# Cross-attention on eight cores: six matmuls on zeros behind the key projection, the first maxima ahead of the look at the mask

## The chip, the cores and the metric

The kernel runs on the 8 NeuronCores of one Trainium2 chip. Each core takes 4 of the 32 batch items and works alone; nothing is exchanged. A core has TensorE (in the rows PE for its matmuls, PEld for its weight loads), VectorE (DVE), ScalarE (ACT), GpSimd (POOL) and SyncE (SP), which issues all DMAs here. The engines run their own instruction lists and meet at semaphores. The metric is the device time in microseconds of the slowest core, as the median of several runs.

## The reference

Per batch item (256 queries, 256 keys, width 256, 16 heads of 16):

```python
qs = (q @ wq).reshape(Bq, Lq, H, HD).transpose(0, 2, 1, 3)
ks_ = (k @ wk).reshape(Bq, Lk, H, HD).transpose(0, 2, 1, 3)
vs = (v @ wv).reshape(Bq, Lk, H, HD).transpose(0, 2, 1, 3)
scores = einsum('bhqd,bhkd->bhqk', qs, ks_) / sqrt(HD)
scores = where(mask[:, None, :, :], -inf, scores)     # True is masked out
attn = einsum('bhqk,bhkd->bhqd', softmax(scores, axis=-1), vs)
out = attn.transpose(0, 2, 1, 3).reshape(Bq, Lq, H * HD) @ wo + q
out = (out - mean) / sqrt(var + 1e-5) * gamma + beta
```

Here k and v are both the context. The mask is True on the first 192 or more keys of each item, so that only the last 64 keys can ever take part.

## The kernel before

Keys are cut into four blocks of 64, the last one first. The kernel works on that first block straight away and meanwhile looks at the mask of the other three: where every entry there is True, the rest of the program runs for one block (`blocks = 1`), else for four. With this data it is one. The **look** is four steps: VectorE takes the least value of each partition of `m_look` (L625, into `least_row`), TensorE turns that column into a row (L819, into `p_w`), VectorE takes the least of the row (L639) and compares it (L641, into `one_block`). Each engine then loads `one_block` into a register and branches (`take_way`, L209 and L210).

The work of a core is 8 **units**, u = 0 to 7: a batch item b and a half of the heads. A unit is: `max_first` (L839, four matmuls that give all scores roughly), `maxima` on VectorE (L649 `row_max`, L661 `neg_max`), `turn_max` on TensorE (L875, two transposes), a copy on ScalarE (`copy_max`, L507), `scores` (L906, 12 matmuls), the exponentials (L517), `weigh` (L932, 16 matmuls), the quotients on VectorE, and the output projection and layer norm for every second unit.

Ahead of the units stands a start-up whose order is written out by hand on each engine:

- **TensorE**: three matmuls on zeros (L771, `WARM = 3`, operands `neg_max0`, which VectorE has set to 0); `project_k` (L781, plain f32 operands); `project_q(0)` (L810, 12 matmuls in three groups of four: high part times high part, `wq_lo`, `x_lo`, all of type fp32r); the turn of the look (L819); `project_v` (L794, f32); `max_first(0)` and `max_first(1)`; the branch; the second `project_k`; `turn_max(0)`; `project_q(1)`; `scores(0)`.
- **VectorE**: `x_lo` (L597), `wq_lo` (L621), the look's first step (L625), `k_hi` (L630), the copy of half of the queries into `q_mask` (L637, waits for `project_q(0)`), the look's other steps (L639, L641), `kT_lo` (L607), the branch, `maxima(0)`.
- **ScalarE**: `x_hi` (L448), `wq_hi` (L490, waits for the DMA of `wq`), `kT_hi` (L460), mask rows (L440), `x_hi` of the next item, the other half of the queries (L467), `copy_v` (L483), `copy_q` (L476), the branch, `copy_max(0)`.
- **POOL** makes constants, then `k_hi` and `k_lo` (L318) from `kT_hi` and `kT_lo`.
- **SP** issues the loads in the order context, `wk`, `x`, `wq`, mask, `m_look`, and the others.

A matmul on f32 operands is written once in the program and stands as two MATMUL records in the trace (three of L771 as x6); one on fp32r operands stands as one.

Of the kernel before, what the change touches and what calls it, by code (L numbers as in the profile page):

```python
# [18 lines left out]
U16 = mybir.dt.uint16  # L19
I32 = mybir.dt.int32  # L20
ACT = mybir.ActivationFunctionType
ALU = mybir.AluOpType
AX = mybir.AxisListType

CORES = 8
P = 128
# [8 lines left out]
def build(nc, x, x_t, ctx_t, mask_t, wq, wk, wv, wo, gamma, beta, out):  # L35
# [17 lines left out]
    LATE = [n for n in range(TILES) if n not in EARLY]  # L53
    LAST = TILES - QT
    WARM = 3
    SCALE = float(HD) ** -0.5

    ctx = ExitStack()
    with ctx:
        def sb(name, shape, dt=F32):  # L60
            return ctx.enter_context(nc.sbuf_tensor(name, shape, dt))
# [4 lines left out]
        def sem(name):  # L66
            return ctx.enter_context(nc.semaphore(name))


        ident = sb("ident", [P, P])  # L70
# [20 lines left out]
        m_look = sb("m_look", [P, (GROUPS - 1) * BK * B * S // P], U8)  # L91
# [20 lines left out]
        neg_max = [sb(f"neg_max{n}", [P, QT, 2, BK]) for n in range(2)]  # L112
# [15 lines left out]
        least_row = sb("least_row", [P, 1])  # L128
# [4 lines left out]
        sc = [ctx.enter_context(nc.psum_tensor(f"sc{n}", [P, 2, 512], F32)) for n in range(2)]  # L133
        p_w = [bank(f"p_w{n}") for n in range(2)]
# [21 lines left out]
        s_look_in = sem("s_look_in")  # L156

        s_const, s_zero = sem("s_const"), sem("s_zero")
        s_beside = [sem(f"s_beside{n}") for n in range(2)]
        s_look, s_look_turned, s_one_block = sem("s_look"), sem("s_look_turned"), sem("s_one_block")  # L160
# [21 lines left out]
        N_IDENT, N_HEAD_PICK, N_HEAD_ROWS, N_MAIN, N_ALL = 2, 5, 10, 14, 17  # L182
# [396 lines left out]
        def _(dve):  # L579
# [41 lines left out]
            dve.tensor_tensor(wq_lo[:, :, :], wq_in[:, :, :], wq_hi[:, :, :].bitcast(F32),  # L621
                              ALU.subtract).then_inc(s_wq_lo, 1)

            dve.wait_ge(s_look_in, 16)
            dve.tensor_reduce(least_row[:, :], m_look[:, :].bitcast(U16), AX.X, ALU.min).then_inc(s_look, 1)  # L625

            r = HALF[0]
            dve.wait_ge(s_const, N_HEAD_ROWS)
            dve.wait_ge(s_kT_hi, 1)
# [5 lines left out]
            r = HALF[1]  # L635
            dve.wait_ge(s_q_proj, 1)
            dve.tensor_copy(q_mask[1][r, 0, :, :], p_queries[0][r, :].rearrange("p (g s) -> p g s", g=NG)).then_inc(s_q_mask_too, 1)  # L637
            dve.wait_ge(s_look_turned, 1)
            dve.tensor_reduce(least_all[:, :], p_w[0][0:1, 0:P], AX.X, ALU.min).then_inc(s_look, 1)  # L639
            dve.wait_ge(s_look, 2)  # L640
# [126 lines left out]
        def _(pe):  # L767

            pe.wait_ge(s_zero, 1)
            for _ in range(WARM):  # L770
                pe.matmul(sc[1][:, 1, 0:2 * P], neg_max[0][:, 0, :, :], neg_max[0][:, :, :, :], start=True, stop=True)  # L771

            def project_k(blocks, n, p):
                i = count(blocks, n, p)
                pe.wait_ge(s_ctx[n][p], 16)
                pe.wait_ge(s_wk, 16)
                if i > 1:
                    pe.wait_ge(s_kT_lo, i - 1)
                for g in range(NG):
                    for t in range(DT):  # L780
                        last = pe.matmul(p_k[:, g * P:(g + 1) * P], wk_sb[:, t, g * P:(g + 1) * P], cT[:, n, p, t, :],  # L781
                                         start=(t == 0), stop=(t == DT - 1))
                last.then_inc(s_k_proj, 1)

            def project_v(blocks, n, p):
                i = count(blocks, n, p)
                pe.wait_ge(s_ctx[n][p], 16)
                pe.wait_ge(s_wv, 16)
                if value_bank(n, p) is p_q:
                    pe.wait_ge(s_q_lo, 3)  # L790
                elif i > 1:
                    pe.wait_ge(s_v_copied, i - 1)
                for t in range(DT):
                    last = pe.matmul(value_bank(n, p)[:, 0:D], cT[:, n, p, t, :], wv_sb[:, t, :], start=(t == 0), stop=(t == DT - 1))  # L794
                last.then_inc(s_v_proj, 1)

            def project_q(b, blocks=1):

                if b == 1:
                    pe.wait_ge(s_v_copied, len(projected(blocks)) - 1)  # L800
                elif b:
                    pe.wait_ge(s_q_lo, b - 1)
                for n, (wl, xr, s_w, s_xr) in enumerate(((wq_hi, x_hi, s_wq_hi, s_x_hi), (wq_lo, x_hi, s_wq_lo, s_x_hi),
                                                         (wq_hi, x_lo, s_wq_hi, s_x_lo))):
                    pe.wait_ge(s_w, 1)
                    pe.wait_ge(s_xr, b + 1)
                    for g in range(NG):
                        for t in range(DT):

                            last = pe.matmul(p_queries[b][:, g * S:(g + 1) * S], wl[:, t, g * P:(g + 1) * P],  # L810
                                             xr[b % 2][:, t, :], start=(n == 0 and g == 0 and t == 0),
                                             stop=(n == 2 and t == DT - 1), skip_group_check=True)
                last.then_inc(s_q_proj, 1)

            project_k(1, 0, 0)
            project_q(0)
            pe.wait_ge(s_const, N_MAIN)
            pe.wait_ge(s_look, 1)
            pe.transpose(p_w[0][0:1, 0:P], least_row[:, :], ident[:, :]).then_inc(s_look_turned, 1)  # L819
            project_v(1, 0, 0)  # L820

            def max_first(u):

# [18 lines left out]
                last.then_inc(s_max_mm[u % 2], 1)  # L842

            max_first(0)
            max_first(1)

            def rest(blocks):
# [190 lines left out]
```

## Time and profile before

| | |
|---|---|
| median of 3 runs (range) | 70.6 us (70.59 to 70.79) |
| the profiled execution's own time | 70.25 us |
| its span (slowest core, core 5) | 68.4 us |
| spans of the 8 cores | 67.2 to 68.4 us |
| TensorE busy | 57.4 us, 84% of the span |
| VectorE, ScalarE, GpSimd busy | 49.5, 44.8, 36.0 us |
| chain that ended last, by engine | PE 71%, DMA 8%, DVE 6%, others under 3% each |

Times are read from the start of a core's span, its first instruction. The profiled execution took 1.85 us more than its slowest core's span. The slices of the page (40 of 1.71 us) show TensorE at 9 tenths from about 10 us to 62 us with one dip near 15.4 us, and at 4 tenths near 8 us. A matmul's time runs to a modelled end, so in a stream of them each is longer than the distance to the next; what a stream costs is the distance from its first start to the next group's start. The granted clock stands at 1.00 in the page until a record says otherwise, also where the spacing of the matmuls is that of the lower clock.

### The profile page before, as it was taken

Reading aid. Unit: us, or ns where it says so; the run is one execution under the profiler, and the core shown is the slowest. Engines: PE = TensorE matmul, PEld = TensorE weight load, DVE = VectorE, ACT = ScalarE, POOL = GpSimd, SP = SyncE. Lnnn points to the kernel's source line nnn. Section 1 sums busy time; section 2 is a strip of 40 time slices with the busy share of each in tenths; the row PEclk is TensorE's granted clock in tenths of the full one; section 3 lists DMA queues with packets and bytes.
Section 4 is the critical chain, followed back from the end, with each engine's and each line's share of the span. In section 5 each row is a group of like instructions: output and inputs, shape, how many; then the busy total and the mean of one; then the engine's idle time right before and its main releaser. Section 6 shows DMA issues by size and latency. Waiting matters only on the chain.

```text
span 68.4 us, 1260 instructions; the slowest of 8 cores (67.2 to 68.4 us)
## 1 busy us (share of the span) xinstructions
PE 57.4 (84%) x387; PEld 42.9 (63%) x387; DVE 49.5 (72%) x110; ACT 44.8 (66%) x92; POOL 36.0 (53%) x57
## 2 busy tenths in 40 slices
PE   2949399997999999999999999999999999980000
PEld 2709198896887679676767676676775874830000
DVE  3760479569999999799396699697696495889500
ACT  5970876596478989997999869965755852530000
POOL 4770077399996009970008993380570699558000
PEclk9999999999999999999999999999999999999955
DMA  0798999979200000000000000002002002203330
GB/s 0 183 176 190 287 318 285 287 246 306 61 0 0 10 0 0 0 0 10 0 0 0 10 0 0 0 5 77 0 0 77 10 0 77 77 14 98 104 120 9
DMA packets 3772, 5.19 MB, mean 76 GB/s; under 512 B 432, under 2 KB 2224, under 8 KB 3760
## 3 DMA queue, kind: packets, MB, share of 16 engines
q1 hardware_dynamic: 3760, 5.05, 26.8%
q8 instruction: 5, 0.08, 0.5%
q14 instruction: 7, 0.06, 0.3%
HBM read 4.00 MB, written 1.05 MB: 74 GB/s over the span
## 4 chain that ended last, share of the span: by engine, by line
PE 71%; DMA 8%; DVE 6%; ACT 2%; issue 2%; SPq 2%; POOL 1%; DVEq 0%; POOLq 0%
PE sc L906 24%; PE p_w L932 12%; DMA wq_in<-wq 8%; PE sc L839 7%; PE p_q L810 7%; PE p_v L948 5%; PE p_q L948 5%; PE p_v L810 4%; PE sc L875 3%; PE p_v L794 3%; DVE row_max L649 2%; PE p_q L794 2%; DVE stats L706 1%; POOL rstd L410 1%; PE sc L965 1%
## 5 line engine op out<-in xcount | busy, mean ns | idle before, releaser
L318 POOL TENSOR_TENSOR k_hi<-kT_hi,head_rows 64x512 fp32r<-64x512 f32 x7 | 8.1, 1161 | 13.5 <-PE sc L906 9.7
L649 DVE TENSOR_REDUCE row_max<-sc 128x16 f32<-128x1024 f32 x8 | 9.8, 1223 | 4.5 <-PE sc L839 4.4
L517 ACT ACTIVATE probs<-sc 128x512 f32<-128x512 f32 x16 | 9.4, 596 | 4.2 <-PE sc L906 4.0
L318 POOL TENSOR_TENSOR k_lo<-kT_lo,head_rows 64x512 fp32r<-64x512 f32 x8 | 8.7, 1090 | 1.9 <-DVE kT_lo L607 1.5
L906 PE MATMUL sc<-q_lo,k_hi 64*128 64x256 f32 x32 | 8.0, 329 | 0.0
L507 ACT ACTIVATE q_max<-sc 64x256 fp32r<-64x256 f32 x16 | 6.1, 380 | 2.6 <-PE sc L875 2.4
L906 PE MATMUL sc<-q_mask,k_hi 128*128 128x256 f32 x32 | 7.5, 316 | 0.0
L364 POOL TENSOR_TENSOR rstd<-var_eps,neg_half 128x1 f32<-128x1 f32 x6 | 3.4, 571 | 7.7 <-DVE var_eps L699 7.0
L839 PEld LDWEIGHTS sc<-k_hi,q_mask 128*128 128x128 f32 x32 | 4.8, 210 | 2.6 <-issue 2.5
L906 PE MATMUL sc<-q_max,k_lo 128*128 128x256 f32 x32 | 6.4, 280 | 0.0
L839 PE MATMUL sc<-k_hi,q_mask 128*128 128x256 f32 x32 | 6.3, 328 | 0.0
L906 PEld LDWEIGHTS sc<-q_lo,k_hi 64*128 64x128 f32 x32 | 4.7, 184 | 2.2
L906 PEld LDWEIGHTS sc<-q_mask,k_hi 128*128 128x128 f32 x32 | 4.9, 188 | 1.2
L597 DVE TENSOR_TENSOR x_lo<-xT,x_hi 128x512 fp32r<-128x512 f32 x4 | 3.5, 894 | 2.9 <-ACT x_hi L448 2.9
L932 PE MATMUL p_w<-probs,ones_pair 128*32 128x256 f32 x64 | 5.1, 391 | 0.0
L906 PEld LDWEIGHTS sc<-q_max,k_lo 128*128 128x128 f32 x32 | 4.9, 189 | 0.0
L932 PE MATMUL p_w<-probs,v_pair 128*32 128x256 f32 x64 | 4.9, 379 | 0.0
L448 ACT ACTIVATE x_hi<-xT 128x512 fp32r<-128x512 f32 x4 | 2.5, 627 | 3.1 <-DMA xT<-x_t 2.4
L376 POOL TENSOR_TENSOR y<-y,gamma_sb 128x256 f32<-128x256 f32 x5 | 3.8, 769 | 1.1 <-ACT y L536 0.8
L527 ACT ACTIVATE guess<-p_w 128x256 f32<-128x256 f32 x8 | 3.0, 378 | 1.7 <-PE p_w L932 1.5
L671 DVE TENSOR_TENSOR miss<-p_w,guess 128x256 f32<-128x256 f32 x8 | 3.4, 420 | 1.1 <-ACT guess L529 1.0
L440 ACT ACTIVATE q_mask<-m_in 64x512 fp32r<-64x512 uint8 x6 | 3.8, 631 | 0.4 <-DMA m_in<-mask_t 0.4
(96 smaller groups left out, 127.9 us busy)
## 6 DMA issues: line engine op xcount, KB each, us to landing
xT<-x_t SPq DMA_DIRECT2D x4, 256.0 KB, 5.6
x_in<-x SPq DMA_DIRECT2D x4, 256.0 KB, 6.9
out<-y SPq DMA_DIRECT2D x8, 128.0 KB, 2.0
cT<-ctx_t SPq DMA_DIRECT2D x2, 128.0 KB, 4.3
wk_sb<-wk SPq DMA_DIRECT2D x1, 256.0 KB, 3.9
wq_in<-wq SPq DMA_DIRECT2D x1, 256.0 KB, 5.6
wv_sb<-wv SPq DMA_DIRECT2D x1, 256.0 KB, 6.3
wo_sb<-wo SPq DMA_DIRECT2D x1, 256.0 KB, 6.8
```

What stands on the lines that cost most here:

```text
L318: return pool.tensor_tensor(to, kT[r, :, b % PB, :].bitcast(F32).unsqueeze(2).to_broadcast([r.stop - r.start, NG, HH, BK]), head_rows[r, : ...
L376: pool.tensor_tensor(y[m][:, t, :], y[m][:, t, :], gamma_sb[:, :], ALU.mult).then_inc(s_scaled, 1)
L440: last = act.activation(q_mask[half][r, b, :, :], m_in[r, 0, b, :].unsqueeze(1).to_broadcast([BK, NG, S]), ACT.Copy, scale=-BIG)
L507: last = act.activation(q_max[half][r, b % 2, g, :], sc[u % 2][r, 0, 0:S], ACT.Copy)
L517: last = act.activation(probs[u % 2][:, half * 2:half * 2 + 2, :], sc[u % 2][:, half, :].rearrange("p (c s) -> p c s", c=2), ACT.Exp, scal ...
L597: dve.tensor_tensor(x_lo[b % 2][:, :, :], xT[b % XT_BUFS][:, :, :], x_hi[b % 2][:, :, :].bitcast(F32), ALU.subtract).then_inc(s_x_lo, 1)
L649: dve.tensor_reduce(row_max[u % 2][:, kb, :], sc[u % 2][:, :, :].rearrange("p h (r c) -> p (h r) c", c=BK), AX.X, ALU.max).then_inc(s_max_ ...
L810: last = pe.matmul(p_queries[b][:, g * S:(g + 1) * S], wl[:, t, g * P:(g + 1) * P], xr[b % 2][:, t, :], start=(n == 0 and g == 0 and t == ...
L839: last = pe.matmul(sc[u % 2][:, 1 - half, t * HH * BK:(t + 1) * HH * BK], q_mask[half][:, b, g, t * P:(t + 1) * P], k_hi[half][:, b % 2, g ...
L906: last = pe.matmul(sc[u % 2][:, half, c * S:(c + 1) * S], left[:, 2 * c:2 * c + 2, :], right, start=(n == 0 and c == 0), stop=(n == len(te ...
L932: last = pe.matmul(p_w[u % 2][c * PQ:(c + 1) * PQ, n * S:(n + 1) * S], v_pair[:, kb, b, g * PG + c, :] if n else ones_pair[:, :], probs[u ...
L948: last = pe.matmul(out_bank(b, t), attn[b % 2][:, g, t * P:(t + 1) * P], wo_sb[:, g, :], start=(g == 0), stop=(g == NG - 1))
```

## The change

Two things on TensorE and one on VectorE. TensorE gets a second stretch of matmuls on zeros, six of the form of the first three, between `project_k` and `project_q(0)`; they write a bank that `max_first(1)` overwrites later. `max_first(0)` moves ahead of the turn of the look and of `project_v`; `max_first(1)` stays behind them. On VectorE the look's first step moves from behind `wq_lo` to behind the copy of the queries.

```diff
+    FILL = 6
...
-            dve.wait_ge(s_look_in, 16)
-            dve.tensor_reduce(least_row[:, :], m_look[:, :].bitcast(U16), AX.X, ALU.min).then_inc(s_look, 1)
-
             r = HALF[0]
             dve.wait_ge(s_const, N_HEAD_ROWS)
             dve.wait_ge(s_kT_hi, 1)
...
             dve.wait_ge(s_q_proj, 1)
             dve.tensor_copy(q_mask[1][r, 0, :, :], p_queries[0][r, :].rearrange("p (g s) -> p g s", g=NG)).then_inc(s_q_mask_too, 1)
+            dve.wait_ge(s_look_in, 16)
+            dve.tensor_reduce(least_row[:, :], m_look[:, :].bitcast(U16), AX.X, ALU.min).then_inc(s_look, 1)
             dve.wait_ge(s_look_turned, 1)
...
-            for _ in range(WARM):
-                pe.matmul(sc[1][:, 1, 0:2 * P], neg_max[0][:, 0, :, :], neg_max[0][:, :, :, :], start=True, stop=True)
+            def idle_turns(n):
+                for _ in range(n):
+                    pe.matmul(sc[1][:, 1, 0:2 * P], neg_max[0][:, 0, :, :], neg_max[0][:, :, :, :], start=True, stop=True)
+            idle_turns(WARM)
...
             project_k(1, 0, 0)
+            idle_turns(FILL)
             project_q(0)
-            pe.wait_ge(s_const, N_MAIN)
-            pe.wait_ge(s_look, 1)
-            pe.transpose(p_w[0][0:1, 0:P], least_row[:, :], ident[:, :]).then_inc(s_look_turned, 1)
-            project_v(1, 0, 0)
...
             max_first(0)
+            pe.wait_ge(s_const, N_MAIN)
+            pe.wait_ge(s_look, 1)
+            pe.transpose(p_w[0][0:1, 0:P], least_row[:, :], ident[:, :]).then_inc(s_look_turned, 1)
+            project_v(1, 0, 0)
             max_first(1)
```

TensorE, the start of its list before. `p_w` with `wk_sb` is the key projection, `p_q` the first query projection, `p_w` with `least_row` the turn of the look, `p_v` with `wv_sb` the value projection, `sc` with `q_mask` the first maxima of units 0 and 1:

```order
L771 MATMUL sc<-neg_max 128x256 x3
L781 MATMUL p_w<-cT,wk_sb 128x128 x4
L810 MATMUL p_q<-x_hi,wq_hi 128x256 x4
L810 MATMUL p_q<-x_hi,wq_lo 128x256 x4
L810 MATMUL p_q<-x_lo,wq_hi 128x256 x4
L819 MATMUL p_w<-ident,least_row 1x128
L794 MATMUL p_v<-wv_sb,cT 128x256 x2
L839 MATMUL sc<-k_hi,q_mask 128x256 x8
L209 TENSOR_LOAD one_block
```

The same place of TensorE's list now (the lines have moved by 3 to 30):

```order
L774 MATMUL sc<-neg_max 128x256 x3
L786 MATMUL p_w<-cT,wk_sb 128x128 x4
L774 MATMUL sc<-neg_max 128x256 x6
L815 MATMUL p_q<-x_hi,wq_hi 128x256 x4
L815 MATMUL p_q<-x_hi,wq_lo 128x256 x4
L815 MATMUL p_q<-x_lo,wq_hi 128x256 x4
L841 MATMUL sc<-k_hi,q_mask 128x256 x4
L849 MATMUL p_w<-ident,least_row 1x128
L799 MATMUL p_v<-wv_sb,cT 128x256 x2
L841 MATMUL sc<-k_hi,q_mask 128x256 x4
L210 TENSOR_LOAD one_block
```

The six stand between the two projections, and the eight matmuls of the maxima are split into four ahead of the look's turn and the value projection and four behind.

VectorE from `wq_lo` to the first maxima before:

```order
L621 TENSOR_TENSOR wq_lo<-wq_in,wq_hi 128x512
L625 TENSOR_REDUCE least_row<-m_look 128x1
L630 TENSOR_TENSOR k_hi<-kT_hi,head_rows 64x512
L637 CAST q_mask<-p_q 64x512
L639 TENSOR_REDUCE least_all<-p_w 1x1
L641 TENSOR_SCALAR one_block<-least_all 1x1
L607 TENSOR_TENSOR kT_lo<-p_w,kT_hi 128x256
L209 TENSOR_LOAD one_block
```

The same place of VectorE's list now:

```order
L622 TENSOR_TENSOR wq_lo<-wq_in,wq_hi 128x512
L628 TENSOR_TENSOR k_hi<-kT_hi,head_rows 64x512
L635 CAST q_mask<-p_q 64x512
L637 TENSOR_REDUCE least_row<-m_look 128x1
L639 TENSOR_REDUCE least_all<-p_w 1x1
L641 TENSOR_SCALAR one_block<-least_all 1x1
L608 TENSOR_TENSOR kT_lo<-p_w,kT_hi 128x256
L210 TENSOR_LOAD one_block
```

The reduction of `m_look` has changed places with `k_hi` and the copy of the queries, and now stands right ahead of the step that needs its result back from TensorE. The lists of ScalarE, GpSimd and SP are as they were, as are those of TensorE and VectorE behind the branch.

## Rows read from the trace of the kernel before

**Rows 1.** Spans and mean granted TensorE clock of two of the cores.
```profile
core 4: 67.6 us, clock 0.937
core 5: 68.4 us, clock 0.977
```

**Rows 2.** The chain that ended last, core 5: start us, us, what.
```profile
2.17 5.59 DMA wq_in<-wq
7.79 0.64 ACT wq_hi L490
8.47 2.93 PE p_q L810 x12
11.61 1.75 PE p_v L794 x4
...
14.23 1.24 DVE row_max L649
16.01 0.44 PE sc L875 x2
```

**Rows 3.** Timeline of TensorE, core 5: start us, us, engine, line, instruction, count.
```profile
1.25 2.93 PE L771 MATMUL sc<-neg_max 128*128 128x256 f32 x6 [1.25 <-DVE neg_max L580]
5.30 2.05 PE L781 MATMUL p_w<-cT,wk_sb 128*128 128x128 f32 x8 [1.12 <-DMA wk_sb<-wk]
12.80 1.86 PE L839 MATMUL sc<-k_hi,q_mask 128*128 128x256 f32 x8
14.51 1.06 PE L781 MATMUL p_w<-cT,wk_sb 128*128 128x128 f32 x8
16.20 0.72 PE L810 MATMUL p_v<-x_hi,wq_hi 128*128 128x256 f32 x4
17.23 0.64 PE L810 MATMUL p_v<-x_lo,wq_hi 128*128 128x256 f32 x4
```

**Rows 4.** The zero operand's tile, core 5: duration min/median/max, first and last start.
```profile
L771 PE MATMUL sc<-neg_max x6: 634/634/796, 1.3 to 3.5; 128*128 128x256 f32 x6
```

**Rows 5.** Timeline of TensorE, core 4.
```profile
5.16 1.13 PE L781 MATMUL p_w<-cT,wk_sb 128*128 128x128 f32 x8 [0.98 <-DMA wk_sb<-wk]
8.35 1.22 PE L810 MATMUL p_q<-x_hi,wq_hi 128*128 128x256 f32 x4 [2.05 <-ACT wq_hi L490]
11.28 1.07 PE L794 MATMUL p_v<-wv_sb,cT 128*128 128x256 f32 x4
15.19 0.44 PE L875 MATMUL sc<-ident,neg_max 128*128 128x128 f32 x2 [0.41 <-DVE neg_max L661]
```

**Rows 6.** TensorE by quarter microseconds, core 4: busy (x), granted clock, DMA share, GB/s.
```profile
7.75:8.00 0.25, 0.00 (x0) 0.87 0.79 242
...
11.25:11.50 0.25, 0.25 (x3) 0.80 1.08 320
```

**Rows 7.** Timeline of VectorE, core 5.
```profile
9.49 0.95 DVE L625 TENSOR_REDUCE least_row<-m_look 128x1 f32<-128x768 uint16 x1 [0.35 <-DMA m_look<-mask_t]
11.44 0.69 DVE L637 CAST q_mask<-p_q 64x512 fp32r<-64x512 f32 x1 [0.16 <-PE p_q L810]
12.16 0.28 DVE L639 TENSOR_REDUCE least_all<-p_w 1x1 f32<-1x128 f32 x1
```

**Rows 8.** Timeline of VectorE, core 4.
```profile
12.04 0.28 DVE L639 TENSOR_REDUCE least_all<-p_w 1x1 f32<-1x128 f32 x1
13.50 1.23 DVE L649 TENSOR_REDUCE row_max<-sc 128x16 f32<-128x1024 f32 x1 [0.68 <-PE sc L839]
```

**Rows 9.** Timeline of TensorE, core 0.
```profile
5.74 2.05 PE L781 MATMUL p_w<-cT,wk_sb 128*128 128x128 f32 x8 [1.56 <-DMA wk_sb<-wk]
...
10.35 0.27 PE L819 MATMUL p_w<-ident,least_row 128*1 128x128 f32 x1
```

**Rows 10.** Timeline of ScalarE, core 4.
```profile
12.70 1.10 ACT L483 ACTIVATE v_pair<-p_v 64x128 f32<-64x128 f32 x4
13.83 1.28 ACT L476 ACTIVATE q_max<-q_mask 64x512 fp32r<-64x512 f32 x2
```

## The prediction

> **What bounds the kernel now.** I read the spans by core first: 67.2 to 68.4 us, the slowest being core 5 [rows 1]. The reader should then follow the chain of waits through its first quarter [rows 2]: the DMA of `wq` lands at 7.77 us, ScalarE rounds it, TensorE starts `project_q(0)` at 8.47 and works without a pause to the maxima, VectorE reduces them from 14.23, and `turn_max(0)` starts at 16.01. From there TensorE is full to the last units. Two cores give the same distance from `turn_max(0)` to the end of the span: core 5 has 68.4 - 16.01 = 52.4 us, core 4 has 67.6 - 15.19 = 52.4 [rows 1, 2, 5]. So the whole question is when `turn_max(0)` starts on the core where it starts last, and the rest is taken as a constant, 52.4 us.
>
> The second thing to see is TensorE's clock. On core 5 the twelve fp32r matmuls of `project_q(0)` take 2.93 us [rows 2]; the same twelve take 17.23 + 0.64 - 16.20 = 1.67 us later [rows 3]. The first are at 1.2 GHz, the second at 2.4. The key projection shows the same pair: 2.05 us against 1.06 [rows 3]. On core 4 the key projection took 1.13 us already at 5.16 [rows 5], so its clock was at 2.4 GHz right behind the three matmuls on zeros; it fell just before 8.0 us, in the pause of 2.05 us for `wq_hi`, and rose again near 11.3 [rows 5, 6], 2.9 us after work had resumed at 8.35. On core 5 it rose only about 14.4 (the eight of L839 still take 1.86 us, the key projection behind them 1.06) [rows 3], 5.9 us after work had resumed at 8.47. So the cores differ in when the clock rises, and the slowest core is the one with the latest rise.
>
> **The six matmuls on zeros.** They are f32, each two records. Three of them put their first start at 1.3 and their last at 3.5 us [rows 4], so a record costs (3.5 - 1.3) / 5 = 0.44 us at 1.2 GHz. At 2.4 GHz the four records of the f32 `project_v` take 1.07 us with their tail [rows 5]; half of 0.44, 0.22, is the step. Six matmuls are twelve records: 12 x 0.44 = 5.3 us at the lower clock, 12 x 0.22 = 2.6 us at the higher. What they stand beside is the wait for `wq_hi`, 1.12 us on core 5 between 7.35 and 8.47 and 2.05 us on core 4 [rows 2, 3, 5]. The cover is shorter than the stretch at either clock on core 5; on core 4 it is nearly long enough at the higher.
>
> The Trainium skill, "TensorE: Matmul & The Clock Gate", section "Back-to-back issue gap", gives N / 1.2 ns for a matmul of N columns at the lower clock, which is 213 ns for 256 columns and by an estimate from it 1.3 us for six. The rows here have it four times that for f32 operands (0.44 us a record, two records a matmul), and the rows decide. By the smaller figure the zeros would end in the wait for `wq_hi` and the sum would be near the one of rival (c).
>
> Now core 5. Its key projection starts at 5.30 and its eight records at 1.2 GHz step by 0.22, so the zeros begin near 7.1. From 5.30 on TensorE has no pause now. When does the clock rise? The rows bound it by 2.9 us (core 4) and 5.9 us (core 5) after uninterrupted work starts, so between 8.2 and 11.2. I take 11.2, core 5's own row, because the slowest core decides and among eight there is one with a late rise. Then (11.2 - 7.1) / 0.44 = 9.3 records pass at the lower clock and 2.7 x 0.22 = 0.6 us follow: the zeros end at 11.8. `project_q(0)`, long ready, takes 1.67 us instead of 2.93 and ends at 13.5, where before it ended at 11.4. The higher clock gives 1.3 us back, and the zeros have cost 3.3.
>
> **The look behind the copy.** Before, the reduction of `m_look` (0.95 us) ran at 9.49, in VectorE's wait for `project_q(0)`, and cost nothing; the copy of the queries started at 11.44 and the look's third step at 12.16, 0.72 later [rows 7]. Now between these two stand the copy (0.69), the reduction (0.95), and TensorE's turn, which can't be issued ahead any more: a weight load and a matmul of 0.27 us at the higher clock [rows 9], say 0.4 with the load and two hand-overs near 0.05. That is 0.69 + 0.95 + 0.4 + 0.05 = 2.1 us against 0.72, so +1.35 us. Everything behind it waits on VectorE's list: the comparison, `kT_lo`, the branch, `maxima(0)`. From the third step to `turn_max(0)` core 4 needs 15.19 - 12.04 = 3.15 us [rows 5, 8]. Was this list the last to arrive before? On core 4 yes, nearly: the 0.68 us ahead of L649 is put down to TensorE's maxima [rows 8], but TensorE had gone through them and into its own branch by then, as it did `project_v` from 11.28 in 1.07 us [rows 5]; what VectorE sits in is the branch. On core 5 it wasn't: with the low clock TensorE's `project_v` and maxima came last, and the maxima were reduced at 14.23 [rows 2]. The bound from below for this edit is therefore nothing, if TensorE were late anyway, and from above 1.35. In the new order TensorE's clock is high by then and `max_first(0)` stands in front, so it is never late: I take 1.35.
>
> **The maxima moved ahead.** They can start 0.7 us behind `project_q(0)`, when the copies are done, and end before the reduction of `m_look` does; VectorE is not there to use them. Gain: nothing. They leave TensorE idle for about 0.7 us ahead of them and again for the look. Behind the turn TensorE has `project_v`, four maxima, the branch and the second key projection, some 0.8 + 0.6 + 0.3 + 1.1 = 2.8 us, against the 3.15 us of VectorE: hidden by 0.3. If this cover is gone it costs the difference, at most 0.3. ScalarE's `copy_v` (1.10) and `copy_q` (1.28) [rows 10] wait for `project_v`, which ends about 3.0 us behind `project_q(0)`; they end at 5.4, against `copy_max(0)` wanted at 5.7. Hidden by 0.3 as well, and `scores(0)` has 0.4 more behind `project_q(1)`. POOL's `k_lo` comes from `kT_lo`, which keeps its distance to `turn_max(0)`.
>
> **The sum.** Core 5: 13.5 (end of `project_q(0)`) + 0.72 + 1.35 + 3.15 = 18.7 us for `turn_max(0)`, against 16.01: +2.7. Span 18.7 + 52.4 = 71.1. The profiled execution took 70.25 us with a span of 68.4, so 71.1 answers to 73.0. The median of the runs shown is 70.6, 0.35 above the profiled one, which would make 73.3. I go a little under, as the latest rise and the median's surplus need not meet again: **73.1 us**, 2.5 us slower, 3.5%.
>
> What core 4 would do, for contrast: if its clock stays up, the zeros run from 6.1 to 8.7, `project_q(0)` ends near 10.4 instead of 11.3, and `turn_max(0)` comes at 10.4 + 0.72 + 1.35 + 3.15 = 15.6, +0.4. Even the core for which the zeros do their best loses, since 0.9 gained on TensorE is less than 1.35.
>
> **Rivals.**
> (a) The clock rises early on every core, at the 2.9 us of core 4's row. Core 5: 8.2, so 2.5 records at the low clock, 9.5 x 0.22 = 2.1 us, zeros end 10.3, queries 12.0, `turn_max(0)` 17.2: +1.2, 71.8 us. For it: three or four times 2.9 in a row is possible. Against it: core 5's own 5.9.
> (b) The look's new place costs nothing, since something else is last anyway: +2.7 - 1.35, so 71.9 us. Against it: nothing on TensorE is that late once its clock is high.
> (c) The zeros are cheap: each costs one step of the fp32r matmuls, 2.93 / 12 = 0.24 us [rows 2]. 1.5 us from 7.1 on core 5 end at 8.6, just behind `wq_hi`. The queries end at 11.5, and 11.5 + 0.72 + 1.35 + 3.15 = 16.7: +0.7, 71.3 us. Against it: L771's own spacing.
> (d) The other side: the clock is up on all cores before the key projection ends and never falls. Core 5's key projection is then over at 6.3, the zeros at 8.9, the queries at 10.6, and `turn_max(0)` at 15.8, 0.2 before its old time; with the smallest steps 0.3. That is 70.3 us, faster by 0.3 to 0.4%. It decides if the three matmuls at the start lift the clock everywhere by 5.3 us. Core 4 shows that it happens, core 5 that it doesn't always.
> (e) The six do not do what they are for, the clock staying low through them: zeros end at 12.4, queries at 15.3, and with the rest 75.6 us or more. Against it: zeros lifted core 4's clock.
>
> **How the numbers follow.** Chances: forecast 0.62, (a) 0.16, (b) 0.07, (c) 0.06, (d) 0.04, (e) 0.03, no change by a mixture of (c) and (d) 0.02. The range: from rival (a) at 71.8, less 0.2, up to the forecast with the latest key projection. That is core 0's, 5.74 [rows 9]: a rise 5.9 us later at 11.6, zeros until 12.2, queries until 13.9, `turn_max(0)` at 19.1, span 71.5, 73.7 by the median; 0.2 more for the covers of 0.3 that may be gone. So 71.6 to 73.9, which leaves out (c), (d), (e) and the edges. By 0.3% (0.2 us, about what a measurement of this kernel can tell from no change): slower takes the forecast, (a), (b), (c) and (e), 0.94; the same 0.03; faster 0.03.
>
> **What the new profile would show.** The twelve records of L774 behind the key projection, ending between 10 and 12.5 us on the slow cores and near 8.7 on those whose key projection took 1.1 us. `project_q(0)` in about 1.7 us. The reduction of `m_look` right behind the copy, and the look's third step 2.1 us behind the copy's start instead of 0.7. `turn_max(0)` between 15.5 and 19 us by core, and 52.4 us from it to each core's end. I am wrong if `project_q(0)` starts by 9 us on all cores, if the third step follows sooner, or if the distance of 52.4 changes.

## The result and the profile after

The changed kernel takes 72.53 us (median of 10 runs, 72.13 to 73.14), the kernel before 70.67 us beside it (10 runs, 70.32 to 71.45). The ratio is 1.0272 with a 95% interval of 1.0236 to 1.0308: 1.9 us slower. In some executions of every kernel the cores of one die show a lower clock and the time is longer; all ratios here leave those executions out, and three of the profiled executions below (VectorE's half, the twelve zeros, the last kernel) were such ones. The forecast was 73.1 us within 71.6 to 73.9 and slower; the direction and the range hold, and the loss was put at 2.5 us where it is 1.9.

The profiled execution took 72.68 us, the slowest span in it is 70.8 us. Spans and mean granted clock of two cores, to be set against [rows 1]:

```profile
core 1: 70.8 us, clock 0.981
...
core 7: 67.9 us, clock 0.971
```

The mean granted clock is higher on every core than it was on the same core (0.971 to 0.987 over the eight, 0.937 to 0.977 before), and the kernel is slower all the same. These means count the start of a span as 1.00 also where the matmuls step at the lower clock (core 5 of before has 0.977 with a rise at 14.4 us), so what the clock does in the start-up is read from the steps below. The spread between cores in the one profiled execution of each has grown from 1.2 us to 2.9.

The start of the chain that ended last, core 1, against [rows 2] (start us, us, what; of the pieces only the long ones):

```profile
1.24 4.02 DMA wk_sb<-wk
5.39 2.05 PE p_w L786 x8
7.44 3.97 PE sc L774 x12
11.41 1.44 PE p_q L815 x12
...
13.60 0.96 DVE least_row L637
...
16.48 1.24 DVE row_max L649
```

Before, the chain came through the DMA of `wq` and met TensorE at 8.47 us. Now it comes through the DMA of `wk`, and four new microseconds of matmuls on zeros stand on it; `wq_hi` is ready at 8.67 us there and the queries start at 11.06. And the look's reduction, which was in nobody's way, is a link of the chain.

TensorE's timeline on core 2, whose `turn_max(0)` is the latest of the eight, against [rows 3]:

```profile
5.36 2.05 PE L786 MATMUL p_w<-cT,wk_sb 128*128 128x128 f32 x8 [1.18 <-DMA wk_sb<-wk]
7.20 4.41 PE L774 MATMUL sc<-neg_max 128*128 128x256 f32 x12
11.26 0.82 PE L815 MATMUL p_q<-x_hi,wq_hi 128*128 128x256 f32 x4
...
12.39 0.64 PE L815 MATMUL p_q<-x_lo,wq_hi 128*128 128x256 f32 x4
13.86 0.71 PE L841 MATMUL sc<-k_hi,q_mask 128*128 128x256 f32 x4 [0.83 <-ACT q_mask L468]
14.89 0.27 PE L849 MATMUL p_w<-ident,least_row 128*1 128x128 f32 x1 [0.32 <-DVE least_row L637]
...
18.35 0.44 PE L881 MATMUL sc<-ident,neg_max 128*128 128x128 f32 x2 [0.41 <-DVE neg_max L661]
```

The zeros run from 7.20 to the start of the queries at 11.26, 4.06 us for twelve records: between twelve steps at the lower clock (5.3 by [rows 4]) and twelve at the higher (2.6). The queries behind them take 12.39 + 0.64 - 11.26 = 1.77 us. Over the eight cores the zeros take 2.4 to 4.06 us up to the queries' start, and the queries 1.8 to 1.95 us. The two idle times in brackets, 0.83 and 0.32, are the ones that the new order makes.

VectorE and GpSimd on the same core, against [rows 7, 8]:

```profile
13.07 0.69 DVE L635 CAST q_mask<-p_q 64x512 fp32r<-64x512 f32 x1 [3.00 <-PE p_q L815]
13.79 0.95 DVE L637 TENSOR_REDUCE least_row<-m_look 128x1 f32<-128x768 uint16 x1
15.20 0.28 DVE L639 TENSOR_REDUCE least_all<-p_w 1x1 f32<-1x128 f32 x1 [0.45 <-PE p_w L849]
16.14 2.13 POOL L319 TENSOR_TENSOR k_lo<-kT_lo,head_rows 64x512 fp32r<-64x512 f32 x2 [4.70 <-DVE kT_lo L608]
17.93 0.37 DVE L661 TENSOR_SCALAR neg_max<-row_max 128x16 f32<-128x16 f32 x1
```

From the copy to the look's third step there are 15.20 - 13.07 = 2.13 us, and 18.35 - 15.20 = 3.15 from there to `turn_max(0)`. Both distances are the same to 0.01 us on all eight cores. The end of the span comes 51.9 to 52.7 us behind `turn_max(0)`, as before.

### The profile page after: what moved, and what is told of

Same layout as the page of the kernel before. It is cut to its first block, busy times and chain, and to the rows that moved or that the text cites. A ratio compares the mean times of both kernels' runs of the same rounds, so it can differ in the third digit from the quotient of the medians.

```text
span 70.8 us, 1284 instructions; the slowest of 8 cores (67.9 to 70.8 us)
## 1 busy us (share of the span) xinstructions
PE 59.2 (84%) x399; PEld 44.1 (62%) x399; DVE 50.0 (71%) x110; ACT 44.8 (63%) x92; POOL 37.1 (52%) x57
## 4 chain that ended last, share of the span: by engine, by line
PE 72%; DVE 9%; DMA 6%; issue 2%; ACT 1%; POOL 1%; DVEq 1%; SPq 1%; POOLq 0%
PE sc L912 23%; PE p_w L938 11%; PE sc L841 6%; DMA wk_sb<-wk 6%; PE sc L774 6%; PE p_q L954 4%; PE p_v L954 4%; PE p_q L815 4%; PE p_v L815 4%; PE p_w L786 3%; PE sc L881 3%; DVE row_max L649 2%; PE p_q L799 1%; DVE least_row L637 1%; DVE stats L706 1%
## 5 line engine op out<-in xcount | busy, mean ns | idle before, releaser
L774 PE MATMUL sc<-neg_max 128*128 128x256 f32 x18 | 7.1, 567 | 1.2 <-DVE neg_max L581 1.2
L774 PEld LDWEIGHTS sc<-neg_max 128*128 128x128 f32 x18 | 5.2, 301 | 2.3 <-DVE neg_max L581 1.2
L786 PE MATMUL p_w<-cT,wk_sb 128*128 128x128 f32 x16 | 3.2, 361 | 1.4 <-DMA wk_sb<-wk 1.2
```

## The experiments

Each ratio is to the kernel before on the same chip and in the same comparison. The comparisons ran on three chips, and the median of before moved between 70.7 and 71.2 us with them, so kernels of different comparisons are compared by their ratios. For each core the traces give three marks: the start of the copy of the queries, the look's third step, and `turn_max(0)`.

**One part at a time.** Four kernels ran together: the zeros alone, the new order alone, and each engine's half of the order.

*The six zeros alone:*

```diff
             project_k(1, 0, 0)
+            for _ in range(FILL):     # 6
+                pe.matmul(sc[1][:, 1, 0:2 * P], neg_max[0][:, 0, :, :], neg_max[0][:, :, :, :], start=True, stop=True)
             project_q(0)
```

> Only the six matmuls on zeros behind the key projection; all else in the order of before. Theory (two terms: zeros late on the cores with a late clock, and 1.4 us on VectorE's look list): on the slow cores the first query projection ends near 13.0 us instead of 11.4, and from the copy of the queries to turn_max(0) the old 3.88 us stand, so the latest turn_max(0) is near 16.9 us against 16.0: ratio 1.010 to 1.016. Rival (the whole loss is the zeros, the look's place is free): ratio 1.025 or more, as for the full change.

Measured: 1.0067 (1.0026 to 1.0108), under the theory's bounds, which the upper end of the interval just reaches, and far from the rival's. TensorE, VectorE and `turn_max(0)` on core 6, the latest of the eight:

```profile
7.57 4.30 PE L818 MATMUL sc<-neg_max 128*128 128x256 f32 x12
11.51 0.82 PE L811 MATMUL p_q<-x_hi,wq_hi 128*128 128x256 f32 x4
...
13.32 0.69 DVE L638 CAST q_mask<-p_q 64x512 fp32r<-64x512 f32 x1 [1.66 <-PE p_q L811]
...
17.20 0.44 PE L878 MATMUL sc<-ident,neg_max 128*128 128x128 f32 x2 [0.41 <-DVE neg_max L662]
```

The mechanism is as expected: queries late, then the old 3.88 us from the copy to `turn_max(0)`. Against the one profiled execution of before `turn_max(0)` is 1.2 us later on the latest core. Against its usual executions the loss is much less: in eleven executions of before in this comparison the slowest span was 68.5 to 69.6 us, median 69.2, while the profiled execution had 68.4. The zeros' kernel had 69.3 to 69.9, median 69.5.

*The new order alone:* VectorE's reduction behind the copy, `max_first(0)` ahead of the turn and of `project_v`, no zeros between the projections.

```diff
             [TensorE]
             project_q(0)
-            [turn of the look]
-            project_v(1, 0, 0)
             max_first(0)
+            [turn of the look]
+            project_v(1, 0, 0)
             max_first(1)
...
             [VectorE, behind wq_lo]
-            [reduction of m_look]
...
             [copy of the queries]
+            [reduction of m_look]
```

> Only the new order (look's first step behind the copy, first maxima of unit 0 ahead of the look's turn), no zeros between the projections. Theory: every core has 2.13 us from the copy of the queries to the look's third step instead of 0.73, so about 1.3 us later on cores whose clock is up, about 1.0 on a core whose clock rises last: ratio 1.014 to 1.020. Rival (look's place free): 1.000 to 1.003.

Measured: 1.0198 (1.0109 to 1.0287). The look's place is not free. Three cores have 5.28 us from the copy to `turn_max(0)`, five have 5.8 to 6.4; one of each kind. Core 2, TensorE at the higher clock by the time of the turn:

```profile
10.95 0.69 DVE L635 CAST q_mask<-p_q 64x512 fp32r<-64x512 f32 x1 [0.85 <-PE p_q L810]
13.08 0.28 DVE L639 TENSOR_REDUCE least_all<-p_w 1x1 f32<-1x128 f32 x1 [0.45 <-PE p_w L843]
16.23 0.44 PE L875 MATMUL sc<-ident,neg_max 128*128 128x128 f32 x2 [0.41 <-DVE neg_max L661]
```

Core 7, still at the lower clock (its mean is 0.895):

```profile
11.93 0.69 DVE L635 CAST q_mask<-p_q 64x512 fp32r<-64x512 f32 x1 [0.85 <-PE p_q L810]
...
13.92 2.00 PE L794 MATMUL p_v<-wv_sb,cT 128*128 128x256 f32 x4
14.17 0.28 DVE L639 TENSOR_REDUCE least_all<-p_w 1x1 f32<-1x128 f32 x1 [0.56 <-PE p_w L843]
...
16.57 1.90 PE L781 MATMUL p_w<-cT,wk_sb 128*128 128x128 f32 x8
18.28 0.42 PE L875 MATMUL sc<-ident,neg_max 128*128 128x128 f32 x2
```

Core 2 needs 5.28 us from the copy to `turn_max(0)`, core 7 6.35: there `project_v` takes 2.00 us, the second key projection 1.90, and TensorE is last. I had expected 1.0 us of loss on such a core; it is more (6.35 against the 4.57 of core 5 before), since `project_v` stands behind the turn now, and the clock is still low for it and for what follows it. This is what the zeros give back in the full change: on all its cores the distance is 5.28.

*TensorE's half:* the order above on TensorE, VectorE's list as before.

> TensorE's new order alone: max_first(0) ahead of the look's turn and of project_v, with VectorE's look reduction left in its old, early place and no zeros. Theory A (VectorE's late reduction is the cost): the turn needs nothing new, the third step comes as soon as TensorE gets to the turn. Reading the trace of after, L841 starts 0.8 us behind the copy and the third step can't come before 1.15 us more, so 1.95 us instead of 0.73: this alone costs 1.1 to 1.2 us, ratio 1.012 to 1.018, and the two moves are not additive. Theory B (only the reduction's 0.95 us counts): ratio under 1.005.

Measured: 1.0155 (1.0048 to 1.0263). The middle is theory A's, the interval just touches B, and the trace decides for A: from the copy to the third step there are 1.64 to 1.72 us on four cores and 2.24 on the four whose maxima ran at the lower clock, where A had put 1.95 or more and B nearly the old 0.73. On core 0 the result of the reduction is ready, and still TensorE comes to the turn only behind the maxima:

```profile
11.32 0.69 DVE L638 CAST q_mask<-p_q 64x512 fp32r<-64x512 f32 x1
12.16 0.73 PE L836 MATMUL sc<-k_hi,q_mask 128*128 128x256 f32 x4 [0.88 <-ACT q_mask L468]
12.73 0.27 PE L844 MATMUL p_w<-ident,least_row 128*1 128x128 f32 x1
13.04 0.28 DVE L640 TENSOR_REDUCE least_all<-p_w 1x1 f32<-1x128 f32 x1 [1.02 <-PE p_w L844]
```

13.04 - 11.32 = 1.7 us instead of 0.73, so this half alone loses 1.0 us on this core and 1.5 where the distance is 2.24, for maxima that VectorE reduces at 14.52.

*VectorE's half:* the reduction behind the copy, TensorE's list as before.

> VectorE's move alone: the look's reduction behind the copy of the queries, TensorE's order as before (turn, project_v, both maxima), no zeros. Theory: third step 2.1 us behind the copy, then 3.15 us to turn_max(0); TensorE's project_v and maxima follow its turn and end about 0.3 us ahead of VectorE's branch: ratio 1.015 to 1.021, within 0.003 of the reorder alone. Rival (TensorE, held up in its list at the turn, becomes last): maxima of unit 0 later than the branch, ratio 0.004 or more above the reorder alone.

Measured: 1.0248 (1.014 to 1.0357). The interval holds both readings, but the trace takes the rival's side on seven cores of eight: 6.3 to 7.2 us from the copy to `turn_max(0)`. From this trace I read distances inside a core and not the span. Core 3:

```profile
12.62 0.95 DVE L637 TENSOR_REDUCE least_row<-m_look 128x1 f32<-128x768 uint16 x1
13.71 0.37 PE L819 MATMUL p_w<-ident,least_row 128*1 128x128 f32 x1 [1.86 <-DVE least_row L637]
13.88 2.00 PE L794 MATMUL p_v<-wv_sb,cT 128*128 128x256 f32 x4
...
15.32 2.27 PE L839 MATMUL sc<-k_hi,q_mask 128*128 128x256 f32 x8
16.78 1.22 DVE L649 TENSOR_REDUCE row_max<-sc 128x16 f32<-128x1024 f32 x1 [1.87 <-PE sc L839]
```

TensorE stands 1.86 us at the turn with `project_v` and the maxima queued behind it, its clock stays at the lower level, and VectorE then waits 1.87 us for the maxima. The eighth, core 7, has 5.29 us, as the cores with a high clock have in the new order. So by the traces, given a late reduction, `max_first(0)` ahead of the turn is the better order on most cores and makes no difference on one; the two times (1.0248 and 1.0198) can't be told apart. By the middles of their intervals, which are wide, the two halves each cost about what both cost together.

**What the zeros cost and give.** Four more kernels, in the order of before.

*Twelve instead of six* (`FILL = 12`):

> Twelve matmuls on zeros behind the key projection instead of six, all else in the order of before. Theory (the stretch's length is what it costs, and its last part runs at 2.4 GHz on every core): twelve records more at 0.21 us, so 2.6 us more than with six on every core: ratio 1.006 + 0.036 = 1.040 to 1.046. Rival (zeros alone don't lift the clock, or it falls again): 5.1 us more, ratio 1.07 or above. Second rival (the six were partly hidden on the slowest core): under 1.035.

Measured: 1.0416 (1.0368 to 1.0464). The second six cost 1.0416 - 1.0067 = 3.5%, 2.5 us, the theory's 2.6. So nothing of the second six is hidden. Of the first six a part is, the part beside the wait for `wq_hi`, 1.12 us on core 5 and 2.05 on core 4 [rows 3, 5], and they buy the higher clock for the queries.

*Six of type fp32r:*

```diff
+            dve.tensor_copy(zero_r[:, :], neg_max[0][...]).then_inc(s_zero, 1)
...
             project_k(1, 0, 0)
+            pe.wait_ge(s_zero, 2)
+            for _ in range(FILL):     # 6
+                pe.matmul(sc[1][:, 1, 0:2 * P], zero_r[:, 0:P], zero_r[:, :], start=True, stop=True)
```

> Six matmuls on zeros of type fp32r (one record each, from a tile that VectorE fills with zeros in its idle start), otherwise the order of before. They take 6 x 0.22 = 1.3 us at 1.2 GHz, 0.6 at 2.4, and so end before or just behind the arrival of wq_hi. Theory (the price of the six is the time by which they outlast the wait for wq_hi): the first query projection starts when it did, within 0.2 us, and on the cores whose clock rose last it now rises earlier: ratio 0.993 to 0.999. Rival (each pause that is filled is worth nothing, the clock rises when it did): 1.000 to 1.003.

Measured: 0.9886 (0.9851 to 0.9921), 0.8 us faster than before and more than the theory gave. Core 2:

```profile
5.93 0.96 PE L822 MATMUL sc<-zero_r 128*128 128x256 f32 x6
...
7.97 0.74 PE L814 MATMUL p_q<-x_hi,wq_hi 128*128 128x256 f32 x4 [1.08 <-ACT wq_hi L492]
...
9.80 0.95 DVE L629 TENSOR_REDUCE least_row<-m_look 128x1 f32<-128x768 uint16 x1 [1.16 <-DMA m_look<-mask_t]
...
11.38 0.69 DVE L641 CAST q_mask<-p_q 64x512 fp32r<-64x512 f32 x1
```

Core 1, the slowest:

```profile
9.11 1.22 PE L814 MATMUL p_q<-x_hi,wq_hi 128*128 128x256 f32 x4 [2.63 <-ACT wq_hi L492]
```

On core 2 the six are over in 0.96 us, the queries start when `wq_hi` is ready and run at 2.4 GHz, and the copy then waits for VectorE, which waits for the DMA of `m_look`. It is not so everywhere: on core 1 the zeros end early, a pause of 2.63 us is left, and the twelve matmuls of the queries take 2.92 us again. Why the kernel wins is in part argued. In the one profiled execution of before the latest `turn_max(0)` is at 16.01 us, in this one at 15.95, so these two traces don't show the 0.8 us; the medians of the slowest spans in this comparison do, 68.6 us against 69.3. What the traces have is that no core here needs the 4.57 us from the copy to `turn_max(0)` that core 5 of before needs.

*Six f32 ahead of the key projection and three behind it* (`WARM = 6`, `FILL = 3`):

> Six f32 matmuls on zeros ahead of the key projection instead of three, and three behind it; order of before. TensorE then works from 1.3 us without a pause over 0.4 us until the queries are done, so that every core's clock should be at 2.4 GHz by about 8 us, and the key projection, which ends at 6 to 7 us, leaves room for three (1.3 us at 2.4 GHz). Theory: the query projection takes 1.7 us on nearly all cores and turn_max(0) comes 0.5 to 1 us sooner on the slowest: ratio 0.988 to 0.994. Rival (the query projection waits for wq_lo, x_lo and VectorE's list, so a high clock buys nothing): 0.998 to 1.002.

Measured: 0.9897 (0.986 to 0.9934), in the theory's bounds; the queries take 1.8 to 2.0 us on all eight cores. But the trace has no `turn_max(0)` that is 0.5 us sooner on the slowest core: core 0 has it at 16.33, behind a `project_v` that takes 1.97 us from 11.95. TensorE had waited 1.16 us for the look's reduction and 0.51 for the DMA of `wv` there, and worked at the lower clock afterwards.

*row_max of unit 0 ahead of VectorE's branch:*

```diff
+            dve.wait_ge(s_max_mm[0], 1)
+            dve.tensor_reduce(row_max[0][:, 0, :], sc[0]..., AX.X, ALU.max).then_inc(s_max_red, 1)
             [branch on the look]
-            [the same reduction]
```

> Order of before, no zeros; VectorE reduces the maxima of unit 0 (row_max) ahead of its branch on the look instead of behind it. The 0.69 us in which VectorE sits in the branch then lies beside the 1.23 us of that reduction. Theory (VectorE's look list with its branch is last on cores whose clock is up): turn_max(0) 0.4 to 0.6 us sooner on those, less on a core whose TensorE is still at 1.2 GHz, which is the slowest: ratio 0.993 to 0.999. Rival (the second key projection on TensorE is last anyway): 0.999 to 1.001.

Measured: 0.999 (0.9955 to 1.0025). The number is the rival's, its reason is not: on the five cores with 3.15 us from the third step to `turn_max(0)` it is VectorE's `neg_max` that comes last. Core 7:

```profile
13.24 1.22 DVE L645 TENSOR_REDUCE row_max<-sc 128x16 f32<-128x1024 f32 x1
13.36 2.13 POOL L319 TENSOR_TENSOR k_lo<-kT_lo,head_rows 64x512 fp32r<-64x512 f32 x2 [1.52 <-DVE kT_lo L608]
14.50 1.02 DVE L669 TENSOR_SCALAR neg_max<-row_max 128x16 f32<-128x16 f32 x1
15.57 0.44 PE L883 MATMUL sc<-ident,neg_max 128*128 128x128 f32 x2 [0.41 <-DVE neg_max L669]
```

`row_max` is done at 14.46, but `neg_max`, an instruction on 16 columns that takes 0.17 to 0.18 us elsewhere, takes 1.02 and ends at 15.52, 0.03 us behind GpSimd's second `k_lo` (13.36 + 2.13 = 15.49). On core 2 of the changed kernel the same: 16.14 + 2.13 = 18.27, and 17.93 + 0.37 = 18.30.

**Both together, and the limit found on the way.** Three kernels, then a last one.

*The full new order with the six zeros of type fp32r:*

> The full new order (look's reduction behind the copy, max_first(0) ahead) with the six matmuls on zeros of type fp32r, a quarter of the length. Theory (zeros and order are two terms): the stretch no longer holds the query projection back, and what remains is the order, 5.28 us from the copy to turn_max(0) against 3.88, less what VectorE's free list lets the copy start earlier (in the fp32r run with the old order the copy waited 0.4 to 1.4 us for VectorE on 5 of 8 cores). Ratio to before 0.997 to 1.006, so 0.008 to 0.017 above the fp32r zeros with the old order. Rival (the new order is as good as the old one where the clock is up, since the copy can start earlier): 0.986 to 0.992.

Measured: 1.0042 (1.0004 to 1.008), 0.0156 above the same zeros with the old order. The theory's two terms hold: 5.28 us from the copy to `turn_max(0)` on six of eight cores, and where the copy came early (10.11 us on core 5) TensorE's maxima could not start before 11.79, as ScalarE's half of the queries was late, so that even there nothing was won. The difference of the two ratios, which come from two chips, puts the order at 1.1 us with the zeros cheap.

*Six f32 ahead of the key projection, six fp32r behind it:*

> Six f32 matmuls on zeros ahead of the key projection and six fp32r ones behind it, order of before. Theory (the clock is what the slowest core lacked): both pauses are filled and the query projection runs at 2.4 GHz on every core; what sets turn_max(0) is then VectorE's list ahead of the copy. Ratio 0.984 to 0.989, at most 0.004 under either of the two parts alone. Rival (the two parts cure the same cores): 0.988 to 0.991, the same as either.

Measured: 0.9874 (0.9838 to 0.9911). It can't be told from either part alone, and theory and rival both lie inside the interval: inconclusive.

*kT_lo early*, with the six fp32r zeros and `row_max` ahead of the branch:

```diff
+            rest_k(1, 0, 0)          # kT_lo, ahead of the look's reduction
             dve.wait_ge(s_look_in, 16)
...
             [look's other steps]
-            rest_k(1, 0, 0)
+            [row_max of unit 0]
             [branch on the look]
```

> Six fp32r matmuls on zeros, and two changes on VectorE: kT_lo stands ahead of the look's reduction instead of behind the look, and row_max of unit 0 ahead of the branch. Theory (in every trace so far in which TensorE is in time, neg_max ends 0.03 us behind the second k_lo of GpSimd, whatever its own 0.17 us would allow; so GpSimd's 2.13 us of k_lo behind kT_lo set turn_max(0), which is why row_max ahead of the branch gained nothing): with kT_lo early GpSimd is through before row_max ends, and from the look's third step to turn_max(0) there are 2.6 to 2.8 us instead of 3.15: ratio 0.981 to 0.986. Rival (the coincidence of neg_max and k_lo means nothing, VectorE's branch sets it): 3.15 less the 0.4 of kT_lo at most where TensorE is in time, but neg_max stays at 0.36 us, and the copy comes 0.4 later: ratio as with the fp32r zeros alone, 0.987 to 0.991.

Measured: 0.9868 (0.9816 to 0.9919). The trace has the theory's distance, 2.58 us from the third step to `turn_max(0)` on five of the eight cores, and none has 3.15. Core 1, whose distance is 14.17 - 11.59, has GpSimd's `k_lo` from 11.04 to 13.17, before `neg_max` starts, and `neg_max` in 0.17 us. Where the clock is late there is more; core 3, the slowest with 68.7 us:

```profile
12.13 1.91 PE L805 MATMUL p_v<-wv_sb,cT 128*128 128x256 f32 x4
...
14.93 1.23 DVE L649 TENSOR_REDUCE row_max<-sc 128x16 f32<-128x1024 f32 x1 [1.59 <-PE sc L853]
```

So seven cores have spans of 66.9 to 67.6 us, and the metric is the eighth. Whether the early `kT_lo` adds to the fp32r zeros the times don't show (0.9868 against 0.9886).

*That kernel with six f32 matmuls ahead of the key projection as well:*

> Six f32 matmuls on zeros ahead of the key projection, six fp32r ones behind it, kT_lo ahead of the look's reduction and row_max of unit 0 ahead of the branch. Theory (the two gains lie on different cores and steps: the zeros lift the clock on the core that is slowest, early kT_lo takes 2.6 us instead of 3.15 from the look's third step to turn_max(0)): the slowest core, which with kT_lo early alone was one still at 1.2 GHz, has the higher clock, and each gain shows: ratio 0.979 to 0.984. Rival (the copy comes later on VectorE by the 0.4 us of kT_lo, now that TensorE no longer holds it up, and eats most of it): 0.985 to 0.989, as with either alone.

Measured: 0.9891 (0.9859 to 0.9922), the rival's number. Its reason, a later copy, doesn't show: the copies start at 10.8 to 11.5 us on the eight cores, and at 10.6 to 11.6 in the kernel with the same zeros and the old list of VectorE. I draw nothing on the time from this trace; one row of it, core 0:

```profile
9.73 0.95 DVE L630 TENSOR_REDUCE least_row<-m_look 128x1 f32<-128x768 uint16 x1 [0.47 <-DMA m_look<-mask_t]
```

VectorE waits for the DMA of `m_look` there, as in the kernel with the fp32r zeros alone. That this wait caps the gain, now that TensorE is in time, is argued from the row and was not tested.

Five kernels are 1.0 to 1.3% faster than before, and so about 4% faster than the changed one: the fp32r zeros alone (0.9886), six f32 ahead and three behind (0.9897), six f32 ahead and six fp32r behind (0.9874), `kT_lo` early (0.9868), and the last one (0.9891). They can't be told from one another.

## Why the prediction was right, and where it was off

**The rest is a constant of 52.4 us.** Held within 0.5 us on every core of the changed kernel.

**The six are twelve f32 records, 5.3 us at one clock and 2.6 at the other, longer than the wait that hides them.** Held: 2.4 to 4.06 us by core, a part of it at either clock, and twelve matmuls cost 2.5 us more than six. Rival (c), cheap zeros in the new order, is the kernel of the full new order with the fp32r zeros. It measured 1.0042, 0.3 us slower than before, where (c) had 0.7: I had left the clock's part out of that rival. The fp32r matmuls step by 0.215 us at the lower clock (core 7 of the new order alone starts its third group of four 0.86 us behind the second), the f32 ones cost two records of 0.44 us each. By the rule of the Trainium skill, "TensorE: Matmul & The Clock Gate", section "Back-to-back issue gap", a matmul of 256 columns steps by 213 ns at the lower clock. The traces agree for fp32r operands and differ by a factor of four for f32 ones.

**What the zeros cost on the slowest core: this term was mis-sized.** My sum had 2.7 - 1.35 = 1.35 us for the zeros; alone they cost 0.67%, about 0.5 us. One part of the miss is the rise. I took it at 11.2 us and had the zeros end at 11.8 and the queries at 13.5. Core 2, whose `turn_max(0)` is the latest, had 11.26 and 13.03. An estimate from the two steps of 0.44 and 0.21 us splits its 4.06 us of zeros into about seven records at the lower clock and five at the higher, a rise near 10.2. That is 0.5 us. The other part is the base. The sum was core 5's new time less its time in one execution of before with a slowest span of 68.4 us, and the middle of the slowest spans of before is 69.2 in the comparison in which the zeros alone cost 0.67%, and 68.7 to 69.3 in the others; beside the changed kernel before took 70.67 us, 0.4 more than that execution. That in a usual execution the slowest core of before is one with a late clock, which the zeros help, is my reading, and no trace of before shows it, as only the one execution was profiled. The nearest is the kernel with `row_max` ahead, where three cores need 4.57 us from the copy to `turn_max(0)`; with the zeros alone no core needs more than 4.0.

**The look behind the copy, +1.35 us.** Held as a distance to 0.06 us: 2.13 against 0.73 from the copy to the third step, 5.28 against 3.88 to `turn_max(0)`. As a time the order costs 1.98% (1.4 us, interval 0.8 to 2.0) without zeros and 1.56% (1.1 us) on top of the fp32r ones. With the 0.67% of the zeros it makes 2.65%, about the 2.72% of the whole change. But I had put it all on VectorE's reduction. The third experiment shows that TensorE's half, for which I had written "gain: nothing" and no price, loses 1.0 us or more by itself, as the turn has to wait for the maxima; the two hide each other, and taking back VectorE's half alone would not have given the 1.35 us back.

**The maxima moved ahead gain nothing.** Held in the changed kernel, where the clock is high by then: 0.83 and 0.32 us idle in front of them and behind them, and `row_max` starts 2.8 us after the maxima began. The cover of 0.3 us behind them held too, with 0.41 us of idle time ahead of `turn_max(0)`. Where the clock is low the move is worth something given the late reduction, as VectorE's half by itself shows (6.3 to 7.2 us against 5.3 to 6.4), and ahead of an early reduction it costs 1.0 us or more.

**What stands between the third step and `turn_max(0)`.** The 3.15 us were right, the reading of them was not. I named VectorE's branch. The branch is there, but moving `row_max` ahead of it gained nothing; in before, too, `neg_max` ends 0.03 to 0.04 us behind the second `k_lo` on seven cores of eight.

**The rivals.** (d), the side of faster, needed the higher clock by 5.3 us on every core; six of eight cores of the changed kernel still had 2.01 to 2.05 us for the key projection. (a) had 71.8 us and the forecast 73.1, and 72.53 lies between them, as the rise near 10.2 us lies between (a)'s 8.2 and my 11.2. (b) fell with the new order alone, and (e) with the queries' 1.77 us. The range held both for the mechanism and by luck: it was wide enough to hold a term for the zeros that was 0.8 us too large.

## What to carry to other kernels

Matmuls that only keep TensorE's clock up are worth their place if they end before the work behind them is ready: count them in the records and steps of their operand type, not in matmuls. Here the same six cost 0.7% as f32 and won 1.1% as fp32r. The short ones leave a pause where they end too early, as on core 1 of the fp32r kernel. A small step whose answer several engines wait for belongs where its engine is idle; moved behind the copy, its 0.95 us and the way to TensorE and back stood in front of all that followed. Where the slowest of eight cores is the metric and the cores differ by chance, one profiled execution is a poor base for the sum: the slowest span of this one was 0.3 to 0.9 us shorter than the median of the later comparisons.

## What the runs showed of the hardware that I had not expected

Where GpSimd was still at the second `k_lo` when VectorE's `neg_max` (128x16, f32) started, `neg_max` ended 0.02 to 0.04 us behind it (or after its own 0.17 us, where less than that was left), whether it took 0.21, 0.36, 0.79 or 1.02 us for that; in the changed kernel so on all eight cores. With `k_lo` over it mostly took 0.17 to 0.18 us. Core 7 of before:

```profile
12.59 2.13 POOL L318 TENSOR_TENSOR k_lo<-kT_lo,head_rows 64x512 fp32r<-64x512 f32 x2 [1.44 <-DVE kT_lo L607]
...
14.38 0.37 DVE L661 TENSOR_SCALAR neg_max<-row_max 128x16 f32<-128x16 f32 x1
```

12.59 + 2.13 = 14.72, 14.38 + 0.37 = 14.75. GpSimd's next instruction, `q_mask`, goes with longer ones too. Core 5 of before, where `k_lo` ended at 15.23:

```profile
15.32 1.48 POOL L344 TENSOR_SCALAR q_mask<-m_in 64x512 fp32r<-64x512 uint8 x1
15.49 0.46 DVE L661 TENSOR_SCALAR neg_max<-row_max 128x16 f32<-128x16 f32 x1
```

It ends 0.63 us after the start of `q_mask` here, and so on three cores of the kernel with `row_max` ahead, three of that with `kT_lo` early and two of the last one (0.23 to 0.58 us long); started later in `q_mask`, it takes 0.17 on most cores and runs to the end of `q_mask` on two. The same shows on a larger instruction: VectorE's `k_hi`, started 0.2 us behind GpSimd's of the same form, takes 1.53 us on all eight cores of the changed kernel, where it takes 0.67 to 0.81 in the fp32r kernel, in which GpSimd's was over or had 0.12 us left. Core 2 of the changed kernel:

```profile
8.33 1.20 POOL L319 TENSOR_TENSOR k_hi<-kT_hi,head_rows 64x512 fp32r<-64x512 f32 x1 [3.04 <-ACT kT_hi L461]
8.55 1.53 DVE L628 TENSOR_TENSOR k_hi<-kT_hi,head_rows 64x512 fp32r<-64x512 f32 x1
```

The Trainium skill, "GPSIMD Engine Reference", section "1. Specifications", says that GpSimd shares its SBUF interfaces with VectorE and contends with VectorE's instructions of two SBUF inputs or of a two-port mode. `k_hi` has two SBUF inputs, and its 1.53 us agree; for `neg_max`, which has one, no run here tells which of the two it is. The early `kT_lo` shortened the distance by 0.57 us, but it moved three things at once; that the shared interface is the cause of `neg_max`'s wait is the reading that fits, not one that was isolated.
